# Each image's attention scores go through memory on a queue of its own, and the last residual is added by TensorE in the projection's bank

## The chip, the cores and the metric

The kernel runs on all 8 cores of one Trainium2 chip, two of the 16 images on each core, with no exchange between cores. The metric is the device time in microseconds of the slowest core.

## What is computed

A small vision tower: patch embedding, then two blocks of attention and feed-forward, 36 tokens an image, 256 features, 16 heads of 16 features. The change lies in the second block. Cut to what matters:

```
h = h + L0_ffn(layernorm(h))                      # res2 in the kernel
# second attention, causal, with relative positions
q, k, v = rope(x @ w_q.T) / 4, rope(x @ w_k.T), x @ w_v.T      # x = layernorm(h)
scores  = q @ k.T + einsum('bhqd,qkd->bhqk', q, rel)           # rel depends on k - q
attn    = softmax(where(causal, scores, -1e18))
ctx     = attn @ v + einsum('bhqk,qkd->bhqd', attn, rel)
h = h + ctx @ w_o.T                               # res3 in the kernel
# second feed-forward: dense product + top-2 of 8 low-rank experts
x = layernorm(h)
h = h + x @ base_w.T + base_b + 2 * sum_e softmax_top2(x @ router)_e * (x @ A_e) @ B_e
```

## The kernel before, in words

Every engine has an instruction stream written out by hand; semaphores (`wait_ge`, `then_inc`) set the order between them. An engine takes its own stream strictly in order, and that includes the transfers that it issues. SyncE (SP) and ScalarE (ACT) issue all transfers. All 72 tokens of a core (two images of 36) are worked together; where an image needs rows of its own, the second one begins at row 64 (`SLOT`), so a tile of both has 100 rows.

**Scores.** The term with the relative position depends on the distance k - q. PE makes it for all distances (L573), ACT and DVE scale it into `qr_sb` (L814, L1168; row = query, 36 distances x 16 heads). To shift each row by its query number it goes through memory: stored into `distance_scores` (`y_dram`) with a pitch of ZROW, read back with a pitch one key shorter (`ZROW - H`) into `rel`. The pure scores are also needed by distance, for the value term; they go the other way, from `s_sb` through `key_scores` (`z_dram`) into `zs`. In the kernel before, SP stores both images in one transfer of STORED = 112 rows of 2304 bytes (L329, L335); then each image's 36 rows are read back by a transfer of its own, image 0 by SP and image 1 by ACT (L292 for `rel`, L297 for `zs`).

**Softmax.** DVE adds `rel` to the scores (`sc`, L1193), takes each head's maximum (`top`, L1197) and shifts the second eight heads (L1200). PE turns keys onto rows: `turn_scores` (L632) and `turn_top` (L639) for the first eight heads, `turn` (L620) for the second; `less_top(c)` (L646) subtracts the maximum from the scores by distance; DVE then adds `zs` (`sz`, L1206), PE turns each half of `sz` (L620). ACT takes the exponentials (L827). `sum_keys` (L657) makes the denominators, `weigh_keys` and `weigh_distances` (L665, L672) the context in banks 6 and 7, DVE divides (`af`, L1215), PE projects (L698, `o1_sb`).

**Residual and router.** DVE adds `res2` to the projection in bank 5 and writes `res3` (L1218). From there PE turns `res3` into columns (L349), which ACT copies out (`xf`, L734); DVE takes mean and variance (L962, L963), ACT makes from them the reciprocal root through Ln and Exp (L841, L843); POOL adds the output bias (L949). PE makes router, first expert product and base product (`routed`, L711, three in a row), DVE the logits (L1226), the gate and the sum.

`keep_clock(b, n)` (L375) issues n products with zeros, 512 columns each, into bank b, ahead of waits of PE. An f32 product is recorded as two matmuls (two passes), a bf16 one or a transpose as one.

Of the kernel before, what the change touches and what calls it, by code (L numbers as in the profile page):

```python
# [14 lines left out]
ALU = mybir.AluOpType  # L15
# [8 lines left out]
L, D, H, E = 36, 256, 16, 16  # L24
# [28 lines left out]
W2_SUM, Q2_CUT = 400, 6  # L53
IN_HID = (0, 1, 2, 3, 6, 7, 4, 5)
WARM_REL, WARM_TOP = 10, 2
BANK_CTX, BANK_DEN, BANK_O1 = (6, 7), (0, 2), 5
EXPAND = EXPERTS * RANK
FA = EXPAND + EXPERTS
FFN = D + FA
# [30 lines left out]
def build(nc, x, tok_w, pos, cols, rows, qkv0_w, o0_w, w1, w2, qkv1_w, o1_w, ffn1_w, lora_b, out):  # L90
    ctx = ExitStack()
    with ctx:
        def sb(name, shape, dt=F32):
            return ctx.enter_context(nc.sbuf_tensor(name, shape, dt))
# [3 lines left out]
        def sem(name):  # L98
            if name not in sems:
                sems[name] = ctx.enter_context(nc.semaphore(name))  # L100
            return sems[name]
# [3 lines left out]
        def bank(b):  # L105
            return psum[:, b, :]
# [46 lines left out]
        ident, parity, mask8, causal = col("ident"), col("parity"), col("mask8"), col("causal")  # L153


        res1, res2, res3 = [sb(f"res{n}", [P, D]) for n in range(1, 4)]
        centred = [sb(f"centred{n}", [P, D]) for n in range(2)]
        stats = sb("stats", [P, 4, 6])
        mv = sb("mv", [P, 4, 2])
# [77 lines left out]
        def scratch_rows(dram, start, step, count, width):  # L237
            return bass.AP(dram.tensor, start, [[step, count], [1, width]])
# [10 lines left out]
        def img(i):  # L249
            return slice(i * L, (i + 1) * L)  # L250

        def slot(i):
            return slice(SLOT * i, SLOT * i + L)
# [26 lines left out]
        def pair_of(t, c, j):  # L280

            return t[0:G2, c * HC + 2 * j:c * HC + 2 * j + 2, :].rearrange("p a e -> p (a e)")

        def conv(m):

            return bank(1 + m)[:, 0:TOK] if m < MH - 1 else bank(0)[:, D:D + TOK]

        block = ctx.enter_context(nc.Block())

        def load_distances(queue, i):  # L290

            queue.dma_start(rel[slot(i)].rearrange("p k h -> p (k h)"),  # L292
                            scratch_rows(y_dram, SLOT * i * ZROW + (L - 1) * H, ZROW - H, L, L * H)).then_inc(sem("rel_in"), 16)

        def load_keys(queue, i):

            queue.dma_start(zs[slot(i)].rearrange("p r h -> p (r h)"),  # L297
                            scratch_rows(z_dram, SLOT * i * (ZROW - H), ZROW, L, L * H)).then_inc(sem("zs_in"), 16)

        @block.sync  # L300
        def _(sp):
# [4 lines left out]
            for a, z in TOKW_PARTS:  # L306
# [17 lines left out]
            load("bias_in", bias_sb[0:TOK, :], rows[0:1, D:].to_broadcast([TOK, D + FA]))  # L324


            sp.wait_ge(sem("y_filled"), 16)
            sp.wait_ge(sem("qr_ready"), PAIRS)
            sp.dma_start(scratch_rows(y_dram, 0, ZROW, STORED, L * H), qr_sb[0:STORED].rearrange("p r h -> p (r h)")).then_inc(sem("qr_stored"), 16)  # L329
            sp.wait_ge(sem("zeroed"), ZEROED["gaps"])  # L330
            sp.wait_ge(sem("qr_stored"), 16)
            load_distances(sp, 0)
            sp.wait_ge(sem("z_filled"), 16)
            sp.wait_ge(sem("s_ready"), 2 * KD)
            sp.dma_start(scratch_rows(z_dram, (L - 1) * H, ZROW - H, STORED, L * H), s_sb[0:STORED].rearrange("p k h -> p (k h)"))\  # L335
              .then_inc(sem("s_stored"), 16)
            sp.wait_ge(sem("s_stored"), 16)
            load_keys(sp, 0)

            sp.wait_ge(sem("y_ready"), KD)  # L340
# [4 lines left out]
        def _(pe):  # L345
# [26 lines left out]
            def keep_clock(b, n, added=False, width=512):  # L372

                for _ in range(n):
                    pe.matmul(bank(b)[:, 0:width], zero.to_broadcast([P, P]), zero.to_broadcast([P, width]), start=not added, stop=True,  # L375
                              skip_group_check=True)
# [272 lines left out]
            def strip(b, j, columns):  # L649

                return bank(b)[32 * j:32 * j + 32, columns]
# [9 lines left out]
            def weigh_keys(c):  # L661

                for i in range(NI):
                    for j in range(PAIRS):
                        pe.matmul(strip(BANK_CTX[c], j, img(i)), pair_of(v3[:, i], c, j), ptf[0:G2, c, j, i, 0:L], start=(i == 0), stop=False,  # L665
                                  skip_group_check=True)

            def weigh_distances(c):
# [9 lines left out]
            turn_scores()  # L678
            less_top(0)
            turn_top()  # L680
            keep_clock(2, WARM_TOP)
            less_top(1)
            pe.wait_ge(sem("shift_ready"), 1)
            turn("pt_full", 2, 1, sc)
            sum_keys(0)
            pe.wait_ge(sem("constant_made"), MADE["rel_value"])
            pe.wait_ge(sem("sz_ready"), 1)
            turn("zt_full", 4, 0, sz)
            sum_keys(1)
            pe.wait_ge(sem("sz_ready"), 2)  # L690
            turn("zt_full", 5, 1, sz)
            for c in range(KD):
                weigh_keys(c)
                weigh_distances(c)
            pe.wait_ge(sem("o1_in"), 16)
            for k in range(KD):
                pe.wait_ge(sem("af1_ready"), k + 1)
                last = pe.matmul(bank(BANK_O1)[0:TOK, 0:D], af[1][:, k, :], o1_sb[:, k, :], start=(k == 0), stop=(k == KD - 1))  # L698
            last.then_inc(sem("o1_full"), 1)
            keep_clock(4, WARM_NORM - 1)  # L700


            pe.wait_ge(sem("res3_ready"), 1)
            columns("xt3_full", 3, res3, TOK, TOK)
            keep_clock(4, 2)
            pe.wait_ge(sem("xf3_ready"), 1)

# [10 lines left out]
            pe.transpose(bank(3)[:, 0:TOK], gate[0:TOK].rearrange("p e r -> p (e r)"), ident[0:TOK, 0:TOK]).then_inc(sem("gt_full"), 1)  # L718
            pe.wait_ge(sem("lorab_in"), 16)
            pe.wait_ge(sem("wf_ready"), 1)  # L720
            for c in range(KD):
                pe.matmul(bank(6 + c)[0:TOK, 0:P], waxf[:, :], lorab_sb[:, c * P:(c + 1) * P], start=True, stop=True)\
                    .then_inc(sem("fb_full"), 1)

        @block.scalar
        def _(act):
# [85 lines left out]
            act.wait_ge(sem("qr_full"), 1)  # L812
            for j in range(QR_ON_ACT):
                nc.scalar.activation(pair_columns(j), pair_distances(j), ACT.Copy, scale=root_of_row).then_inc(sem("qr_ready"), 1)  # L814
            act.wait_ge(sem("s1_full"), 1)
            for c in range(KD):
                nc.scalar.activation(two_pairs(s_sb, c, 0), pair_scores(c)[:, 0:2], ACT.Copy, scale=root_of_row).then_inc(sem("s_ready"), 1)
            act.wait_ge(sem("zeroed"), ZEROED["gaps"])
            act.wait_ge(sem("qr_stored"), 16)
            load_distances(act, 1)  # L820
            table("natural_log_exp_and_others")
            act.wait_ge(sem("s_stored"), 16)
            load_keys(act, 1)

            def exponentials(dst, b):
# [24 lines left out]
        def _(pool):  # L850
# [83 lines left out]
            for k in range(KD):  # L934
# [8 lines left out]
            pool.wait_ge(sem("slot_roots_ready"), 1)  # L943
            pool.tensor_scalar(slot_less[0:ROWS, 0:ROWS], neg_ident[0:ROWS, 0:ROWS], slot_roots[0:ROWS, 0:1], 1.0, ALU.mult, ALU.mult)\
                .then_inc(sem("slot_less_ready"), 1)

            pool.wait_ge(sem("bias_in"), 16)
            pool.wait_ge(sem("res3_ready"), 1)
            pool.tensor_tensor(res3_bias[0:TOK, :], res3[0:TOK, :], bias_sb[0:TOK, 0:D], ALU.add).then_inc(sem("res3_bias_ready"), 1)  # L949

        @block.vector
        def _(dve):
# [262 lines left out]
                dve.scalar_tensor_tensor(out=af[1][:, c, :], in0=rden1[:, c, :], scalar=1.0 / DEN_EPS, in1=bank(BANK_CTX[c])[:, 0:TOK],  # L1215
                                         op0=ALU.min, op1=ALU.mult).then_inc(sem("af1_ready"), 1)
            dve.wait_ge(sem("o1_full"), 1)
            dve.tensor_tensor(res3[0:TOK, :], bank(BANK_O1)[0:TOK, 0:D], res2[0:TOK, :], ALU.add).then_inc(sem("res3_ready"), 1)  # L1218
            dve.wait_ge(sem("res3_ready"), 1)


            moments(3, res3)
            dve.wait_ge(sem("bias_in"), 16)
            dve.wait_ge(sem("router_full"), 1)
            dve.wait_ge(sem("rstd3_ready"), 1)
            link(dve.scalar_tensor_tensor(out=logit[0:TOK, :], in0=bank(0)[0:TOK, 0:EXPERTS], scalar=rstd[0:TOK, 3:4],  # L1226
# [115 lines left out]
```

## Time and profile before

| | us |
|---|---|
| median of 3 runs (lowest, highest) | 60.89 (60.5, 61.27) |
| the profiled execution, its own time | 61.19 |
| its slowest core, first to last instruction (core 7) | 59.5 |
| its fastest core (core 0) | 58.1 |
| busy on core 7: PE, DVE, POOL, ACT | 52.5, 32.3, 25.1, 22.9 |

The profiled execution took 1.7 us more than the span of its slowest core, and 0.3 us more than the median. PE's busy time holds 59 products with zeros (18.1 us), so it is no measure of its work. Times in rows are microseconds from the start of the core's span.

### The profile page before, as it was taken

How to read it: one execution, taken by the hardware profiler on the slowest of the kernel's cores; microseconds unless marked ns; L12 is line 12 of the kernel's file. 1: busy time of each engine (PE TensorE's matmuls, PEld its weight loads, DVE VectorE, ACT ScalarE, POOL GpSimd, SP SyncE). 2: the span in 40 equal slices, each digit the busy share in tenths (PEclk: the TensorE clock that was granted, in tenths of full speed). 3: DMA queues.
4: the chain of work that ended last, by engine and by line, in shares of the span. 5: the costliest groups of instructions: out<-in, count | busy, mean ns of one | idle time of the engine just before them, and what ended most of it. 6: DMA issues, size and time to landing. Idle time of an engine off the chain costs nothing.

```text
span 59.5 us, 1306 instructions; the slowest of 8 cores (58.1 to 59.5 us)
## 1 busy us (share of the span) xinstructions
PE 52.5 (88%) x474; PEld 31.5 (53%) x474; DVE 32.3 (54%) x117; ACT 22.9 (38%) x48; POOL 25.1 (42%) x66
## 2 busy tenths in 40 slices
PE   4999999999999799799796999987997999999520
PEld 1331455369656434679152579935644857638200
DVE  0000000746866497599949776695508959363850
ACT  0350000111959238888939530223810246225000
POOL 4998966709995599439970003500000000040000
PEclk9999999999999999999999999999999999999995
DMA  0698999899999988211000000014261400000001
GB/s 0 154 222 146 269 304 284 169 179 379 420 408 287 318 324 243 101 57 50 33 0 11 0 0 0 0 40 133 40 217 39 105 12 0 0 0 11 0 0 50
DMA packets 3529, 7.44 MB, mean 125 GB/s; under 512 B 395, under 2 KB 1473, under 8 KB 3522
## 3 DMA queue, kind: packets, MB, share of 16 engines
q1 hardware_dynamic: 3372, 7.14, 40.7%
q10 hardware_dynamic: 150, 0.21, 1.4%
q8 instruction: 4, 0.07, 0.5%
q14 instruction: 3, 0.02, 0.1%
HBM read 6.44 MB, written 0.91 MB: 124 GB/s over the span
## 4 chain that ended last, share of the span: by engine, by line
PE 64%; DVE 19%; DMA 5%; issue 4%; ACT 2%; DVEq 1%
PE psum L375 17%; PE psum L356 6%; DMA rel<-distance_scores 5%; PE psum L402 5%; PE psum L620 2%; PE psum L413 2%; PE psum L450 2%; PE psum L477 2%; DVE tap L1072 2%; PE psum L540 2%; PE psum L438 2%; PE psum L698 2%; PE psum L646 2%; PE psum L632 1%; PE psum L573 1%
## 5 line engine op out<-in xcount | busy, mean ns | idle before, releaser
L375 PE MATMUL psum<-const-float32-0.0 128*128 128x512 bf16 (+1 forms) x59 | 18.1, 429 | 0.8 <-PEq L1333 0.8
L375 PEld LDWEIGHTS psum<-const-float32-0.0 128*128 128x128 bf16 x59 | 6.1, 110 | 7.8 <-issue 4.3
L949 POOL TENSOR_TENSOR res_bias<-res,bias_sb 72x256 f32<-72x256 f32 x1 | 0.7, 718 | 14.4 <-DVE res L1218 14.4
L962 DVE BATCH_NORM_STATS2 stats<-psum 72x6 f32<-72x256 f32 x2 | 0.9, 428 | 10.5 <-PE psum L402 9.7
L738 ACT ACT_TABLE_LOAD x4 | 5.1, 1283 | 2.7 <-issue 2.7
L729 ACT ACTIVATE roots<-mv,eps_col 72x1 f32<-72x1 f32 x3 | 0.9, 292 | 8.8 <-DVE mv L963 8.8
L402 PE MATMUL psum<-tokw_sb,x_sb 128*72 128x256 f32 x12 | 3.1, 384 | 0.0
L930 POOL TENSOR_SCALAR w_sb<-w_sb,winv 128x1024 f32<-128x1024 f32 x2 | 2.2, 1118 | 1.9 <-DVE winv L998 1.8
L750 ACT ACTIVATE w_abs<-w_sb 128x1024 bf16<-128x1024 f32 x2 | 2.1, 1058 | 2.1 <-DMA w_sb<-in_w 2.0
L935 POOL COPY x<-xf_scaled 128x144 f32<-128x144 f32 x2 | 0.6, 306 | 5.4 <-DVE xf_scaled L1129 5.4
L925 POOL TENSOR_SCALAR w_sb<-w_sb,winv 128x1024 f32<-128x1024 f32 x2 | 2.2, 1118 | 1.4 <-DVE winv L998 1.4
L1193 DVE SCALAR_TENSOR_TENSOR sc<-psum,slot_roots,rel 100x288 f32<-100x288 f32 x2 | 1.4, 692 | 2.3 <-DMA rel<-distance_scores 2.3
L743 ACT ACTIVATE w2t<-w_sb 128x1024 bf16<-128x1024 f32 x2 | 2.1, 1049 | 1.0 <-POOL w_sb L931 1.0
L402 PEld LDWEIGHTS psum<-tokw_sb,x_sb 128*72 128x72 f32 x12 | 1.6, 143 | 1.4 <-issue 0.6
L783 ACT ACTIVATE psum<-g,cols_sb 128x72 f32<-128x72 f32 x6 | 2.1, 403 | 0.4 <-DVE g L1053 0.4
L931 POOL TENSOR_SCALAR w_sb<-w_sb 128x1024 f32<-128x1024 f32 x2 | 2.1, 1039 | 0.2
L926 POOL TENSOR_SCALAR w_sb<-w_sb 128x1024 f32<-128x1024 f32 x2 | 2.1, 1039 | 0.2
L750 ACT ACTIVATE w2t<-w_sb 128x1024 bf16<-128x1024 f32 x2 | 2.1, 1060 | 0.0
L592 PE MATMUL psum<-qkv_sb,x 128*72 128x256 f32 x8 | 2.1, 387 | 0.0
L734 ACT COPY xf<-psum 128x144 f32<-128x144 f32 x3 | 0.8, 280 | 3.1 <-PE psum L349 2.7
L514 PE MATMUL psum<-g,tap_before 128*128 128x72 f32 x10 | 2.0, 277 | 0.0
L356 PE MATMUL psum<-xs,qkv_sb 128*128 128x72 f32 x16 | 2.0, 275 | 0.0
(227 smaller groups left out, 119.4 us busy)
## 6 DMA issues: line engine op xcount, KB each, us to landing
w_sb<-in_w SPq DMA_DIRECT2D x4, 512.0 KB, 10.0
qkv_sb<-in_qkv_w SPq DMA_DIRECT2D x1, 768.0 KB, 12.9
tokw_sb<-in_tok_w SPq DMA_DIRECT2D x2, 256.0 KB, 5.4
qkv_sb<-in_qkv_w SPq DMA_DIRECT2D x1, 512.0 KB, 7.5
o_sb<-in_o_w SPq DMA_DIRECT2D x2, 256.0 KB, 12.9
ffn_sb<-in_ffn_w SPq DMA_DIRECT2D x1, 392.0 KB, 13.1
tokw_sb<-in_tok_w SPq DMA_DIRECT2D x2, 128.0 KB, 4.4
qkv_sb<-in_qkv_w SPq DMA_DIRECT2D x1, 256.0 KB, 7.7
```

What stands on the lines that cost most here:

```text
L356: last = pe.matmul(bank(b)[:, at:at + TOK], w[:, k, col0:col0 + P], src[k], start=(k == 0), stop=(k == KD - 1), skip_group_check=True)
L375: pe.matmul(bank(b)[:, 0:width], zero.to_broadcast([P, P]), zero.to_broadcast([P, width]), start=not added, stop=True, skip_group_check=True)
L402: last = pe.matmul(bank(0)[0:TOK, 0:D], x_sb[:, k, :], tokw_sb[:, k, :], start=False, stop=(k == KP - 1), skip_group_check=True)
L592: last = pe.matmul(bank(2 * i)[0:G2, 0:D], x3[:, k, i, :], qkv1_sb[:, k, 2 * D:3 * D], start=(k == 0), stop=(k == KD - 1), skip_group_chec ...
L738: nc.scalar.preload_act_table_set(func)
L743: nc.scalar.activation(wt, w, ACT.Copy, bias=-ROUND).then_inc(sem(ready), 1)
L750: nc.scalar.activation(wt, w, ACT.Abs, accum_out=wabs[:, n:n + 1]).then_inc(sem("wabs_ready"), 1)
L783: nc.scalar.activation(conv(m).rearrange("p (i q) -> p i q", q=L), g[:, m, :, 1:L + 1], ACT.Identity, scale=cw[:, 3 * m + 1:3 * m + 2], bi ...
L925: link(pool.tensor_scalar(w, w, winv[:, 0:1], CODE, ALU.mult, ALU.add))
L926: pool.tensor_scalar(w, w, CODE + 1.0, CODE - 1.0, ALU.min, ALU.max).then_inc(sem("w1clip_ready"), 1)
L930: link(pool.tensor_scalar(part, part, winv[:, 1:2], ROUND, ALU.mult, ALU.add))
L931: pool.tensor_scalar(part, part, ROUND + 1.0, ROUND - 1.0, ALU.min, ALU.max).then_inc(sem("w2clip_ready"), 1)
```

## The change

- `store_distances` and `store_keys` store one image's 36 rows instead of 112 rows with both. SP stores and reads back image 0, ACT image 1. ACT's order becomes: its two `qr_sb` copies, store distances, wait for that store, read back distances, its two `s_sb` copies, store keys, the load of the table for the exponentials, wait for the store, read back keys, `top_keys`. Before, ACT did its `s_sb` copies ahead of its first read back and stored nothing.
- On PE the turn of the second eight heads comes straight behind `turn_top`, then `less_top(1)`, two products with zeros, a new product that puts `res2` (by the identity) into `third`, the upper half of bank 6, then both `sum_keys`, then both turns of `sz`.
- The projection adds onto `third` (L698's product). Behind it a second projection, turned: for each half of the features the product of `res2` with the identity and two products of `o1_sb` and `af`, 6 f32 products in all, straight into the columns that ACT copies. The add on DVE, the tile `res3` and the transposes of it are gone; mean and variance are read from `third`.
- The 3 products with zeros that stood before the transposes and the 2 behind them now both stand behind the turned projection and ahead of the router's product.
- The bias is added on DVE behind the variance, not on POOL.

```diff
-BANK_CTX, BANK_DEN, BANK_O1 = (6, 7), (0, 2), 5
+BANK_CTX, BANK_DEN, BANK_O1 = (6, 7), (0, 2), 6
+        third = bank(BANK_O1)[:, D:2 * D]
+        def store_distances(queue, i):
+            queue.wait_ge(sem("y_filled"), 16)
+            queue.wait_ge(sem("qr_ready"), PAIRS)
+            queue.dma_start(scratch_rows(y_dram, SLOT * i * ZROW, ZROW, L, L * H), qr_sb[slot(i)].rearrange("p r h -> p (r h)"))\
+                 .then_inc(sem(f"qr{i}_stored"), 16)
         def load_distances(queue, i):
+            queue.wait_ge(sem("zeroed"), ZEROED["gaps"])
+            queue.wait_ge(sem(f"qr{i}_stored"), 16)
             queue.dma_start(rel[slot(i)] ...
+        def store_keys(queue, i):
+            queue.wait_ge(sem("z_filled"), 16)
+            queue.wait_ge(sem("s_ready"), 2 * KD)
+            queue.dma_start(scratch_rows(z_dram, SLOT * i * (ZROW - H) + (L - 1) * H, ZROW - H, L, L * H),
+                            s_sb[slot(i)].rearrange("p k h -> p (k h)")).then_inc(sem(f"s{i}_stored"), 16)
         def load_keys(queue, i):
+            queue.wait_ge(sem(f"s{i}_stored"), 16)
...
-            sp.dma_start(scratch_rows(y_dram, 0, ZROW, STORED, L * H), qr_sb[0:STORED] ...
+            store_distances(sp, 0)
             load_distances(sp, 0)
-            sp.dma_start(scratch_rows(z_dram, (L - 1) * H, ZROW - H, STORED, L * H), s_sb[0:STORED] ...
+            store_keys(sp, 0)
             load_keys(sp, 0)
...
             turn_scores()
             less_top(0)
             turn_top()
-            keep_clock(2, WARM_TOP)
-            less_top(1)
             pe.wait_ge(sem("shift_ready"), 1)
             turn("pt_full", 2, 1, sc)
-            sum_keys(0)
+            less_top(1)
+            keep_clock(BANK_O1, WARM_TOP)
+            pe.matmul(third[0:TOK], ident[0:TOK, 0:TOK], res2[0:TOK, :], start=False, stop=False, skip_group_check=True)
+            for c in range(KD):
+                sum_keys(c)
             pe.wait_ge(sem("constant_made"), MADE["rel_value"])
-            pe.wait_ge(sem("sz_ready"), 1)
-            turn("zt_full", 4, 0, sz)
-            sum_keys(1)
-            pe.wait_ge(sem("sz_ready"), 2)
-            turn("zt_full", 5, 1, sz)
+            for c in range(KD):
+                pe.wait_ge(sem("sz_ready"), c + 1)
+                turn("zt_full", 4 + c, c, sz)
...
-                last = pe.matmul(bank(BANK_O1)[0:TOK, 0:D], af[1][:, k, :], o1_sb[:, k, :], start=(k == 0), stop=(k == KD - 1))
+                last = pe.matmul(third[0:TOK], af[1][:, k, :], o1_sb[:, k, :], start=False, stop=(k == KD - 1), skip_group_check=True)
             last.then_inc(sem("o1_full"), 1)
+            for c in range(KD):
+                features = slice(c * P, (c + 1) * P)
+                turned = bank(3)[:, c * TOK:(c + 1) * TOK]
+                pe.matmul(turned, res2[0:TOK, features], ident[0:TOK, 0:TOK], start=(c == 0), stop=False, skip_group_check=True)
+                for k in range(KD):
+                    last = pe.matmul(turned, o1_sb[:, k, features], af[1][:, k, :], start=False, stop=(k == KD - 1), skip_group_check=True)
+            last.then_inc(sem("xt3_full"), 1)
             keep_clock(4, WARM_NORM - 1)
-            pe.wait_ge(sem("res3_ready"), 1)
-            columns("xt3_full", 3, res3, TOK, TOK)
             keep_clock(4, 2)
             pe.wait_ge(sem("xf3_ready"), 1)
...
                 nc.scalar.activation(pair_columns(j), pair_distances(j), ACT.Copy, scale=root_of_row).then_inc(sem("qr_ready"), 1)
+            store_distances(act, 1)
+            load_distances(act, 1)
             act.wait_ge(sem("s1_full"), 1)
             for c in range(KD):
                 nc.scalar.activation(two_pairs(s_sb, c, 0), pair_scores(c)[:, 0:2], ACT.Copy, scale=root_of_row).then_inc(sem("s_ready"), 1)
-            act.wait_ge(sem("zeroed"), ZEROED["gaps"])
-            act.wait_ge(sem("qr_stored"), 16)
-            load_distances(act, 1)
+            store_keys(act, 1)
             table("natural_log_exp_and_others")
-            act.wait_ge(sem("s_stored"), 16)
             load_keys(act, 1)
...
-            pool.tensor_tensor(res3_bias[0:TOK, :], res3[0:TOK, :], bias_sb[0:TOK, 0:D], ALU.add).then_inc(sem("res3_bias_ready"), 1)
...
             dve.wait_ge(sem("o1_full"), 1)
-            dve.tensor_tensor(res3[0:TOK, :], bank(BANK_O1)[0:TOK, 0:D], res2[0:TOK, :], ALU.add).then_inc(sem("res3_ready"), 1)
-            dve.wait_ge(sem("res3_ready"), 1)
-            moments(3, res3)
+            moments(3, third)
             dve.wait_ge(sem("bias_in"), 16)
+            dve.tensor_tensor(res3_bias[0:TOK, :], third[0:TOK], bias_sb[0:TOK, 0:D], ALU.add).then_inc(sem("res3_bias_ready"), 1)
```

## Rows read from the trace of the kernel before

**Rows 1.** Spans and granted clock of the cores: core, us, clock.

```profile
core 4: 59.1 us, clock 0.990
...
core 7: 59.5 us, clock 0.986
```

**Rows 2.** The chain of waits of core 7: start us, us, what.

```profile
45.60 0.88 PE psum L632 x8
...
50.42 0.51 ACT pstf L827
...
51.30 1.01 PE psum L698 x4
```

**Rows 3.** Timeline of core 7, transfers and who uses them: start, us, engine.

```profile
39.13 0.33 SPq L329 DMA_DIRECT2D distance_scores<-qr_sb  x1
...
41.13 0.79 ACT L817 ACTIVATE s_sb<-psum,slot_roots 100x144 f32<-100x144 f32 x2 [2.10 <-PE psum L607]
...
41.75 0.31 ACTq L292 DMA_DIRECT2D rel<-distance_scores  x1
...
42.13 1.15 SPq L335 DMA_DIRECT2D key_scores<-s_sb  x1
...
44.77 0.69 DVE L1193 SCALAR_TENSOR_TENSOR sc<-psum,slot_roots,rel 100x288 f32<-100x288 f32 x1 [2.26 <-DMA rel<-distance_scores]
...
45.71 0.32 ACTq L297 DMA_DIRECT2D zs<-key_scores  x1
...
46.07 0.44 ACT L831 ACTIVATE top_keys<-top 100x288 f32<-100x288 f32 x1 [2.69 <-DVE top L1197]
...
48.22 1.31 DVE L1206 SCALAR_TENSOR_TENSOR sz<-psum,slot_roots,zs 100x288 f32<-100x288 f32 x2 [0.69 <-DMA zs<-key_scores]
```

**Rows 4.** The waits of SP's queue, core 7: us in total, times, longest.

```profile
SPq L331 <- DMA distance_scores<-qr_sb: 2.2, 1, 2.2
SPq L92 <- DMA out_tower<-y: 1.4, 1, 1.4
```

**Rows 5.** Timeline of core 7, PE from the scores to the weighing.

```profile
46.80 0.85 PE L639 MATMUL psum<-neg_ident,top_keys 100*72 100x100 f32 x8
47.07 0.46 DVE L1200 TENSOR_TENSOR sc<-sc,top 100x288 f32<-100x288 f32 x1
...
47.49 0.60 PE L375 MATMUL psum<-const-float32-0.0 128*128 128x512 bf16 x2
...
49.11 0.54 PE L620 MATMUL psum<-cols_sb,sz 100*72 100x100 f32 x4
...
50.31 0.34 PE L665 MATMUL psum<-ptf,v 72*32 72x36 f32 x16
```

**Rows 6.** Timeline of core 7, from the projection to the output.

```profile
51.23 1.08 PE L698 MATMUL psum<-o_sb,af 128*72 128x256 f32 x4
...
52.15 0.81 PE L375 MATMUL psum<-const-float32-0.0 128*128 128x512 bf16 x3
52.35 0.42 DVE L1218 TENSOR_TENSOR res<-psum,res 72x256 f32<-72x256 f32 x1 [0.76 <-PE psum L698]
...
52.83 0.34 PE L349 MATMUL psum<-cols_sb,res 72*128 72x72 f32 x2
...
53.21 0.28 ACT L734 COPY xf<-psum 128x144 f32<-128x144 f32 x1 [2.29 <-PE psum L349]
...
53.55 0.42 PE L711 MATMUL psum<-ffn_sb,xf 128*72 128x8 f32 x4
53.81 0.20 ACT L843 ACTIVATE roots<-roots 72x1 f32<-72x1 f32 x1
...
54.19 0.22 DVE L1226 SCALAR_TENSOR_TENSOR logit<-psum,roots,bias_sb 72x8 f32<-72x8 f32 x1 [0.74 <-ACT roots L843]
...
57.41 0.32 SPq L341 DMA_DIRECT2D out_tower<-y  x1
```

**Rows 7.** Timeline of core 7, products of a 128x128 f32 stationary with 72 columns.

```profile
35.81 1.09 PE L356 MATMUL psum<-xf,qkv_sb 128*128 128x72 f32 x8
```

More of the change, by code:

```diff
@@ L153, in build @@
         ident, parity, mask8, causal = col("ident"), col("parity"), col("mask8"), col("causal")
-        res1, res2, res3 = [sb(f"res{n}", [P, D]) for n in range(1, 4)]
+        res1, res2 = [sb(f"res{n}", [P, D]) for n in range(1, 3)]
         centred = [sb(f"centred{n}", [P, D]) for n in range(2)]
@@ L324, in _ @@
             load("bias_in", bias_sb[0:TOK, :], rows[0:1, D:].to_broadcast([TOK, D + FA]))
[L327 to L331, printed above, removed]
-            load_distances(sp, 0)
[L333 to L337, printed above, removed]
+            store_distances(sp, 0)
+            load_distances(sp, 0)
+            store_keys(sp, 0)
             load_keys(sp, 0)
@@ L664, in weigh_keys @@
                     for j in range(PAIRS):
-                        pe.matmul(strip(BANK_CTX[c], j, img(i)), pair_of(v3[:, i], c, j), ptf[0:G2, c, j, i, 0:L], start=(i == 0), stop=False,
+                        pe.matmul(strip(BANK_CTX[c], j, img(i)), pair_of(v3[:, i], c, j), ptf[0:G2, c, j, i, 0:L], start=(i == 0 and BANK_CTX[c] != BANK_O1), stop=False,
                                   skip_group_check=True)
@@ L720, in _ @@
             pe.wait_ge(sem("wf_ready"), 1)
+            pe.wait_ge(sem("res3_bias_ready"), 1)
             for c in range(KD):
@@ L945, in _ @@
                 .then_inc(sem("slot_less_ready"), 1)
-            pool.wait_ge(sem("bias_in"), 16)
-            pool.wait_ge(sem("res3_ready"), 1)
-            pool.tensor_tensor(res3_bias[0:TOK, :], res3[0:TOK, :], bias_sb[0:TOK, 0:D], ALU.add).then_inc(sem("res3_bias_ready"), 1)
         @block.vector
```

## Prediction

> **What bounds the kernel now.** I read the spans first: core 7 sets the time with 59.5 us, core 4 follows with 59.1, so a gain that only core 7 has is worth 0.4 us at most [rows 1]. The clock is full nearly everywhere (0.986 and 0.990) and explains nothing [rows 1]. Then the chain of waits from 39 us on. It has three stretches that the change touches: the way of the distance scores through memory, which the timeline shows better, PE from 45.60 until the last exponential at 50.42, and what follows from the projection at 51.30 [rows 2]. The timeline gives each its members. On the way through memory SP issues the store at 39.13 and waits 2.2 us behind its 0.33 us of issuing [rows 3, 4]; the reads go out at 41.75 and DVE begins the sum at 44.77 [rows 3]. Between 45.60 and the weighing at 50.31, 4.71 us, no row of PE carries an idle time: it is a queue of small products [rows 2, 5]. The keys' way ends at 48.22, when DVE begins `sz` [rows 3]; the first half of `sz` is done 0.65 us later and PE turns it at 49.11, so that way has a slack of 0.2 [rows 5].
>
> **The store of distances.** Removed: one transfer of 112 rows, 252 KB, from issue to landing 0.33 + 2.2 = about 2.6 us (39.13 to 41.75) [rows 3, 4]. Added: two of 36 rows, 81 KB each, at once. Nearest row on the small side: the output's 72 KB land 0.32 + 1.4 = 1.7 us after issue [rows 4, 6]. The two together bring 162 KB, halfway between 72 and 252, so by size 2.15 us, a gain of 0.45; ends: 0 (both queues share what moves the data) and 0.9 (as short as the output). I take 0.3, nearer the 252 KB row, because the rows stay as long and all go at once.
>
> The Trainium skill, page "DMA: Bandwidth & Descriptors", section "Why a DMA increments its semaphore by 16 and not by 1", says that a transfer runs on the largest number of engines up to 16 that divides its rows: 16 for 112 rows, 7 rows each, and 12 for 36, so 3 rows each and, as both transfers take the lowest-numbered, 6 rows on each of 12. By it the busiest engine moves 6 rows in place of 7, and the gain would be some 0.2 us (an estimate), the sum 0.1 us higher. Its section "Issuing engines are not separate DMA queues" speaks against the change too: a second queue saves only issue time, which here is 0.33 us.
>
> **The read back.** On core 7 it took 3.02 us (41.75 to 44.77) [rows 3], with the 252 KB store of keys issued 0.4 us after it; the keys' own read, of the same size and with nothing beside it, took 2.5 (45.71 to 48.22) [rows 3]. After the change the store of keys goes out later relative to the reads (below) and is smaller. I take 2.6, a gain of 0.4 on core 7; ends 0 and 0.5. Together `sc` starts 0.7 us earlier, at about 44.1.
>
> **ACT's queue.** ACT now stands in a wait for its own store before it may do its half of `s_sb`. Queued behind: its two copies (0.79 us), the store of keys, the table load, the read of keys, `top_keys`. The store lands about 41.4, the read's issue takes 0.31, so the copies run 41.8 to 42.6 and not 41.13 to 41.92 [rows 3]; both queues' stores of keys wait for them and go out at about 42.65, where SP's went at 42.13. That store took 3.57 us to 45.70, of which 1.15 was issuing, long because the reads of `rel` had gone out just before (other issues take 0.3) [rows 3]. Later and smaller I expect it 2.6 us: landed at 45.25. Then ACT issues the read until 45.55 and makes `top_keys` until 46.05. PE wants it, by the old spacing, 1.20 us behind its first product (46.80 against 45.60) [rows 2, 5], at 44.9 + 1.2 = 46.1. So it just fits; I book 0.1 us. `zs` lands at 47.8, `sz` is done 0.7 and 1.4 us later, 48.5 and 49.2, ahead of PE (below).
>
> **The softmax stretch on PE.** The same products in another order, which costs nothing by itself as PE works through them without a gap, and one more: `res2` into `third`, two passes of 256 columns, half of the projection's four that take 1.01 us in the chain [rows 2], less the end of the pipeline: 0.45. Its cover would be a wait of PE; there is none in this stretch, so it counts in full. The turn of the second heads now follows `turn_top` directly. It needs the shifted scores, ready at 47.53, and PE would be there at 47.49 [rows 5]: a stall of 0.1. The two turns of `sz` come back to back, 0.47 us apart where one exponential takes 0.51 [rows 2]: 0.05. Sum +0.6 (ends: 0.3, 0.9). PE reaches the weighing 5.3 us after it starts, and asks for `sz` 4.4 us after, 49.3: the keys' way is hidden by 0.8 us.
>
> **Projection to logits.** Before: the projection's last pass is off PE's front at 52.15 (the zeros start), DVE adds 52.35 to 52.77, PE turns from 52.83, ACT copies at 53.21, the router starts at 53.55, DVE's logits at 54.19, released by the router's end at 53.97 (53.55 + 0.42) and the root at 54.01 (53.81 + 0.20) almost together [rows 6]. After: the turned projection is 12 passes. Eight of the same form (128x128 stationary, 72 columns) take 1.09 us [rows 7], less 0.17 for the pipeline's end, 0.115 each; 12 make 1.35. They begin at 52.15 (old times) with nothing between, and the last is off at 53.5, its result there at 53.65; the transposes' was there at 53.17. So the columns come 0.5 us later: the add and two hand-overs that go (1.0 us) are less than the passes that come. The root does not gain from the earlier variance either: on ACT it stands behind the copy of the columns, 53.7 to 53.98, so it is ready at 54.5. Then the zeros. Three used to fill the wait for the add, two the wait for the copy. Now all five follow the turned projection; at 0.81 us for three and 0.60 for two, the third costs 0.21 [rows 5, 6], five take 1.07 us, and the router starts at 53.5 + 1.07 = 54.55, though its input is there at 54.0. That is 1.0 us later than 53.55, its end at 54.95 is later than the root, and the logits start at 55.15 to 55.2. All behind it (gate, sum, output) hangs on the logits, and ax and base products keep their place behind the router, so all shift by 1.0. Ends: +0.4 if a pass takes half as long (the router then starts at 53.9), +1.2. The bias on DVE (0.42, as the add on DVE) lies in the wait for the router; if that cover went it would cost 0.4. POOL's add was on no path.
>
> **Sum**, on core 7: -0.3 -0.4 +0.1 +0.6 +1.0 = +1.0 us, 60.5 us. Core 4 gains less on the read and comes to about the same. The profiled execution stands 1.7 us over its span and 0.3 over the median: 62.2 in its terms, 61.9 as a median, +1.7%.
>
> **Rivals.**
> (a) *ACT's queue becomes the bound* (slower by over 2%). If the store of keys takes as long as before, 3.3 to 3.6 us, it lands at 46.1, ACT issues the read and makes `top_keys` until 46.9, PE waits 0.8 us for it, and everything behind shifts: 62.6. It decides as soon as the store takes more than 2.7 us. For: SP's 1.15 us of issuing [rows 3]; against: the smaller size and the 0.8 us more between the reads and it.
> (b) *The tail costs little or nothing*: the passes run at half the time or the zeros at the end are swallowed; +0.1 to +0.4 in place of +1.0, 61.0. With the store at its short end too, 60.4; below 59.7 (2%) nothing adds up. Against: the passes' own rate in this kernel [rows 7].
> (c) *The split does nothing*: both stores share the engines, landing stays at 2.6 us and the read at its length; 62.5.
>
> **How the numbers follow.** Forecast 0.5, alone 61.3 to 62.4; (a) 0.2; (b) 0.2; (c) 0.1. About 2% (1.2 us) is what a measurement of this kernel can tell from no change: 59.7 and 62.1 are the bounds. Slower by over 2%: a third of the forecast's chance (0.17), most of (a) (0.16) and half of (c) (0.05), 0.38. Faster by over 2%: a quarter of (b) and little else, 0.07. Within: 0.55. The range reaches from (b) with a partly shorter store, 60.7, to beyond (a), 62.9.
>
> **What the changed profile would show.** Right: `rel` used about 0.7 us earlier behind `qr_sb`; ACT's `s_sb` after its read's issue; no idle PE in the softmax but about 5.3 us from first turn to weighing; about 1.35 us of turned projection; five zeros after it, ending later than ACT's copy; logits about 3.0 us after the projection's last pass leaves PE's front, in place of 2.0. Wrong: the router starting right at the copy's end, PE idle before `turn_top` (then (a)), the store's landing unchanged (then (c)), or PE waiting for `sz`, which would give the keys' way weight that I deny it.

## The result, and the profile after

The changed kernel takes 62.04 us (median of 4 runs, 61.85 to 62.25) against 61.05 of the kernel before on the same chip (60.5 to 61.27): ratio 1.0166, 95% interval 1.0111 to 1.0222. It is slower, by 1.0 us; whether by more than 2% the interval leaves open. The profiled execution took 61.86 us, 0.67 more than that of before. Here and below, medians and ratios leave out the few executions in which one die of the chip ran slower at a lower clock.

The spans of the changed kernel (core, us, clock), of the cores shown in [rows 1] and of core 0, which had 58.1 us before:

```profile
core 0: 59.5 us, clock 1.000
...
core 4: 60.0 us, clock 1.000
...
core 7: 60.1 us, clock 1.000
```

Core 7 lost only 0.6 us of span, core 4 0.9 and core 0 1.4; over all eight the median of the spans went from 58.7 to 59.6. The clock is at its higher level on these cores throughout. Before, the granted clock of cores 4 and 7 was 1.00 up to 57.5 us and fell to 0.50 only from 58 us on, behind the last work of every engine, so none of the loss is the clock's.

The way through memory on core 7, from the timeline (start us, us, engine), to be read beside [rows 3]:

```profile
39.17 0.34 ACTq L296 DMA_DIRECT2D distance_scores<-qr_sb  x1
39.18 0.31 SPq L296 DMA_DIRECT2D distance_scores<-qr_sb  x1
...
41.25 0.29 SPq L303 DMA_DIRECT2D rel<-distance_scores  x1
41.54 0.30 ACTq L303 DMA_DIRECT2D rel<-distance_scores  x1
...
41.89 0.78 ACT L834 ACTIVATE s_sb<-psum,slot_roots 100x144 f32<-100x144 f32 x2 [2.81 <-DMA distance_scores<-qr_sb]
...
42.76 0.31 ACTq L310 DMA_DIRECT2D key_scores<-s_sb  x1
...
44.21 0.69 DVE L1203 SCALAR_TENSOR_TENSOR sc<-psum,slot_roots,rel 100x288 f32<-100x288 f32 x1 [1.66 <-DMA rel<-distance_scores]
...
45.03 0.30 ACTq L316 DMA_DIRECT2D zs<-key_scores  x1
...
45.42 0.44 ACT L845 ACTIVATE top_keys<-top 100x288 f32<-100x288 f32 x1 [1.04 <-DVE top L1207]
```

SP's read goes out 2.07 us after its store's issue, ACT's 2.37, though ACT issued its store first; behind the one store of 112 rows it was 2.6. ACT's copies into `s_sb` run 0.76 us later than before and name the store as what they waited for. The keys are nevertheless back earlier: their stores need 2.1 to 2.3 us in place of 3.57, and the 1.15 us of issuing is 0.3. `top_keys` is ready at 45.86, 0.4 us ahead of its first use at 46.26.

The softmax stretch on core 7, the same view, to be read beside [rows 2, 5]:

```profile
45.09 0.85 PE L643 MATMUL psum<-cols_sb,sc 100*72 100x100 f32 x8
...
46.26 0.85 PE L650 MATMUL psum<-neg_ident,top_keys 100*72 100x100 f32 x8
...
47.03 0.54 PE L631 MATMUL psum<-cols_sb,sc 100*72 100x100 f32 x4
...
48.33 0.60 PE L696 MATMUL psum<-res,cols_sb 72*72 72x256 f32 x2
...
48.85 0.46 PE L668 MATMUL psum<-ptf,pair_mask 72*32 72x72 f32 x16
...
49.24 0.88 PE L631 MATMUL psum<-cols_sb,sz 100*72 100x100 f32 x8
...
49.82 0.89 ACT L841 ACTIVATE pstf<-psum 72x400 f32<-72x400 f32 x2 [1.71 <-PE psum L631]
...
50.05 0.34 PE L676 MATMUL psum<-ptf,v 72*32 72x36 f32 x16
...
50.77 0.23 DVE L1225 SCALAR_TENSOR_TENSOR af<-rden,psum 128x72 f32<-128x72 f32 x1 [0.45 <-PE psum L683]
```

From the first turn to the weighing PE takes 4.96 us in place of 4.71. L696 is the new product. From the weighing to the projection it takes 1.10 in place of 0.92: both exponentials of `sz` now run one behind the other just ahead of their use, where the first had been done early.

From the projection on, beside [rows 6]:

```profile
51.15 1.06 PE L709 MATMUL psum<-o_sb,af 128*72 128x256 f32 x4
...
52.04 0.34 PE L714 MATMUL psum<-cols_sb,res 72*128 72x72 f32 x2
...
52.88 0.61 PE L716 MATMUL psum<-af,o_sb 128*128 128x72 f32 x4
...
53.33 1.25 PE L386 MATMUL psum<-const-float32-0.0 128*128 128x512 bf16 x5
53.53 0.28 ACT L749 COPY xf<-psum 128x144 f32<-128x144 f32 x1 [2.82 <-PE psum L716]
...
54.03 0.20 ACT L857 ACTIVATE roots<-roots 72x1 f32<-72x1 f32 x1
54.20 0.49 PEld L725 LDWEIGHTS psum<-ffn_sb,xf 128*72 128x72 f32 x4
54.42 0.36 PE L725 MATMUL psum<-ffn_sb,xf 128*72 128x8 f32 x4
...
54.83 0.22 DVE L1233 SCALAR_TENSOR_TENSOR logit<-psum,roots,bias_sb 72x8 f32<-72x8 f32 x1 [1.49 <-PE psum L725]
...
58.04 0.31 SPq L352 DMA_DIRECT2D out_tower<-y  x1
```

The router's input is ready at 53.81 and the root at 54.23, but PE is in its five zeros until 54.4; the logits now wait for PE where [rows 6] named ACT's root. The chain of waits of core 7 (start us, us, what) says the same. Before:

```profile
53.61 0.37 PE psum L711 x4
...
54.19 0.23 DVE logit L1226
```

After, the zeros stand in it as the largest piece of this stretch:

```profile
52.38 0.45 PE psum L716 x4
52.83 0.22 PE psum L714 x2
53.05 0.45 PE psum L716 x4
53.49 1.09 PE psum L386 x5
54.58 0.22 PE psum L725 x4
...
54.83 0.23 DVE logit L1233
```

### The profile page after: what moved, and what is told of

Its sections match the earlier page's. It is cut to its first block, busy times and chain, and to the rows that moved or that the text cites. A ratio compares the mean times of both kernels' runs of the same rounds, so it can differ in the third digit from the quotient of the medians.

```text
span 60.1 us, 1332 instructions; the slowest of 8 cores (58.9 to 60.1 us)
## 1 busy us (share of the span) xinstructions
PE 53.6 (89%) x486; PEld 33.2 (55%) x486; DVE 32.4 (54%) x117; ACT 22.5 (37%) x48; POOL 24.3 (40%) x65
## 4 chain that ended last, share of the span: by engine, by line
PE 73%; DVE 18%; issue 3%; DVEq 1%; ACT 1%
PE psum L386 21%; PE psum L367 6%; PE psum L413 5%; PE psum L603 3%; PE psum L424 2%; PE psum L631 2%; PE psum L461 2%; PE psum L488 2%; PE psum L709 2%; DVE tap L1082 2%; PE psum L551 2%; PE psum L449 2%; PE psum L657 2%; PE psum L623 2%; PE psum L405 2%
## 5 line engine op out<-in xcount | busy, mean ns | idle before, releaser
L367 PEld LDWEIGHTS psum<-xs,qkv_sb 128*128 128x128 f32 x16 | 1.9, 191 | 0.1
```

Of the source, the lines that this page charges most:

```text
L367: last = pe.matmul(bank(b)[:, at:at + TOK], w[:, k, col0:col0 + P], src[k], start=(k == 0), stop=(k == KD - 1), skip_group_check=True)
```

## Experiments

Each kernel was timed against the kernel before on one chip. The table has, for every profile, the distance between the starts of the named instructions, read from the timelines of all eight cores and taken as the median over them: from the store's issue on SP to the read's issue on SP and on ACT; from the store to `sc`; from PE's first turn to the weighing; on to the projection; on to the logits. From the logits to the output it is 3.21 or 3.22 us in every one. The four kernels with the same one store of distances (before, e2, e4, e7) have 5.26 to 5.59 in "to sc", so a difference of 0.2 or 0.3 us between two rows of that column shows nothing by itself.

```
kernel                       read SP  read ACT  to sc | turn-weigh  weigh-proj  proj-logits | ratio to before, 95%
before                         2.53     2.54    5.26  |   4.77        0.92        2.95      |
changed                        2.07     2.35    5.24  |   5.01        1.09        3.68      | 1.0166 [1.0111, 1.0222]
e1 split only                  2.06     2.34    5.33  |   4.71        0.92        2.95      | 0.9952 [0.9919, 0.9985]
e2 changed, no split           2.53     2.54    5.45  |   5.00        1.09        3.68      | 1.0237 [1.0188, 1.0287]
e3 changed, 2 zeros at end     2.06     2.34    5.27  |   5.01        1.09        3.20      | 1.0103 [1.0067, 1.0139]
e4 order only                  2.53     2.54    5.59  |   4.61        1.06        2.93      | 0.9989 [0.9956, 1.0023]
e5 residual early              2.06     2.35    5.25  |   4.27        1.00        3.23      | 0.9940 [0.9912, 0.9968]
e6 e5, 2 zeros, DVE copies     2.06     2.34    5.14  |   4.26        1.01        2.83      | 0.9888 [0.9843, 0.9934]
e7 e6, no split                2.54     2.54    5.39  |   4.55        0.92        2.86      | 0.9936 [0.9899, 0.9973]
e8 e1 without softmax zeros    2.07     2.34    5.16  |   4.28        0.93        2.95      | 0.9852 [0.9808, 0.9896]
e9 e6, old order               2.07     2.36    5.34  |   4.27        0.92        2.86      | 0.9872 [0.9833, 0.9912]
e10 e1, stores of 48 rows      2.25     2.51    5.35  |   4.72        0.92        2.95      | 0.9984 [0.9948, 1.0021]
e11 e1, SP stores both         1.90     2.35    5.17  |   4.71        0.92        2.95      | 0.9952 [0.9912, 0.9992]
e12 e6, ACT copies             2.06     2.35    5.29  |   4.28        1.00        2.75      | 0.9869 [0.9831, 0.9907]
```

**e1, the split alone.** The kernel before with `store_distances`, `store_keys` and ACT's new order.

```diff
+            store_distances(sp, 0)
             load_distances(sp, 0)
...
+            store_distances(act, 1)
+            load_distances(act, 1)
             act.wait_ge(sem("s1_full"), 1)
```

> The kernel before with one part of the change: each image's stores and reads on a queue of its own; softmax order and tail stay. Tail theory (the loss sits in the projection's tail and in the residual's product): within 0.3 us of the kernel before, since the first use of the scores came a median 5.25 us after the store's issue in the changed kernel and 5.26 before. Queue theory (ACT's wait for its own store, which moves its copies 0.7 us, costs the time): slower by 0.6 to 1.0 us.

60.78 us against 61.10, ratio 0.9952: slightly faster, 0.3 us. The queue theory falls: ACT's wait for its store costs nothing that anything waits for.

Part of the gain lies on the keys' way. In the kernel before, the first turn to the weighing takes 4.71 us on cores 4 and 7, but up to 5.23 on core 5, where ACT makes `top_keys` only when the store of keys has landed and PE then waits for `sz`:

```profile
45.02 0.44 ACT L831 ACTIVATE top_keys<-top 100x288 f32<-100x288 f32 x1 [2.59 <-DMA key_scores<-s_sb]
...
48.18 0.51 PE L620 MATMUL psum<-cols_sb,sz 100*72 100x100 f32 x4 [0.23 <-DVE sz L1206]
```

In e1 it is 4.68 to 4.71 on all eight cores.

**e2, everything but the split.** The changed kernel with SP's one store of 112 rows and ACT's old order.

```diff
-            store_distances(act, 1)
-            load_distances(act, 1)
             act.wait_ge(sem("s1_full"), 1)
...
+            act.wait_ge(sem("qr_stored"), 16)
+            load_distances(act, 1)
```

> The changed kernel with the stores and reads of the kernel before (one store of 112 rows by SP). Tail theory: as slow as the changed kernel, 0.8 to 1.2 us over the kernel before. Queue theory: as fast as the kernel before, within 0.3 us.

62.45 us against 61.10, ratio 1.0237, which is 1.35 us by the medians and 1.45 by the ratio: more than the 0.8 to 1.2 expected. The stretches of PE give 1.1 of it. All of the loss is in this rest; the split gives some 0.4 of it back (1.0237 to 1.0166), though the two intervals touch.

**e3, two zeros ahead of the router.**

```diff
-            keep_clock(4, WARM_NORM - 1)
             keep_clock(4, 2)
             pe.wait_ge(sem("xf3_ready"), 1)
```

> The changed kernel with 2 instead of 5 products with zeros between the turned projection and the router. Tail theory: the router starts when ACT's copy ends, 0.5 us earlier, so 0.4 to 0.6 us faster than the changed kernel, 0.3 to 0.6 us slower than the kernel before. If the zeros keep the clock up, the granted clock falls below 0.99 in the tail and half or more of that is lost.

61.61 us, ratio 1.0103: by the ratios 0.4 us faster than the changed kernel, by the stretch 0.48. The timeline of its core 4, with the router 0.05 us behind the end of ACT's copy:

```profile
53.47 0.60 PE L386 MATMUL psum<-const-float32-0.0 128*128 128x512 bf16 x2
53.67 0.28 ACT L748 COPY xf<-psum 128x144 f32<-128x144 f32 x1 [2.82 <-PE psum L716]
...
54.00 0.42 PE L724 MATMUL psum<-ffn_sb,xf 128*72 128x8 f32 x4
```

In the changed kernel's core 4 the copy starts at 53.45 and the router only at 54.34. The granted clock stayed at 0.999 or more on every core of the profile, so the three zeros kept nothing up.

**e4, the order of the softmax alone.**

```diff
             turn_top()
-            keep_clock(2, WARM_TOP)
-            less_top(1)
             pe.wait_ge(sem("shift_ready"), 1)
             turn("pt_full", 2, 1, sc)
+            less_top(1)
+            keep_clock(6, WARM_TOP)
```

The sums and the turns of `sz` stand in pairs, as in the change; there is no product of the residual.

> The kernel before with only the softmax's new order on PE (turn of the second heads straight behind the first's, both sums together, both turns of the scores by distance together), without the residual's product. Grouping theory (products of one kind in a row take less time on PE): 0.1 to 0.3 us faster than the kernel before. Rival (the order costs nothing and gains nothing, and the residual's product was cheaper than its two passes): within 0.1 us.

61.02 against 61.10, 0.9989: no difference that can be told, as the rival said. By the stretches both theories had a part: on its core 5 the paired products are cheaper for PE,

```profile
48.42 0.46 PE L657 MATMUL psum<-ptf,pair_mask 72*32 72x72 f32 x16
...
48.81 0.88 PE L620 MATMUL psum<-cols_sb,sz 100*72 100x100 f32 x8
...
49.62 0.34 PE L665 MATMUL psum<-ptf,v 72*32 72x36 f32 x16
...
50.72 1.05 PE L697 MATMUL psum<-o_sb,af 128*72 128x256 f32 x4
```

and first turn to weighing falls to 4.61, but weighing to projection rises to 1.06 by the late exponentials. Against this kernel the changed one has 0.43 us more in the two stretches (5.01 + 1.09 less 4.61 + 1.06): that is the residual's product, for which the prediction counted 0.45.

**e5, the residual's products moved into the wait.** `third` and the turned residual are made while the distance scores are under way, in place of 4 of the 10 zeros there; the softmax's two zeros, which had cleared bank 6, go.

```diff
+            pe.wait_ge(sem("s_ready"), 2 * KD)
+            pe.matmul(bank(BANK_O1)[:, D:2 * D], ident[0:TOK, :], res2[0:TOK, :], start=True, stop=False, skip_group_check=True)
+            for c in range(KD):
+                pe.matmul(turned(c), res2[0:TOK, c * P:(c + 1) * P], ident[0:TOK, 0:TOK], start=False, stop=False, ...)
             pe.wait_ge(sem("v3_ready"), 1)
-            keep_clock(0, WARM_REL)
+            keep_clock(0, 6)
...
-            keep_clock(BANK_O1, WARM_TOP)
-            pe.matmul(third[0:TOK], ident[0:TOK, 0:TOK], res2[0:TOK, :], start=False, stop=False, skip_group_check=True)
```

> The changed kernel with the residual's products (token rows and turned, 6 passes) moved into the wait for the distance scores, in place of 4 of the 10 products with zeros there, and without the 2 zeros of the softmax, which the early product makes needless; the 5 zeros ahead of the router stay. Tail theory: from PE's first turn to the weighing 0.8 us shorter (4.2 in place of 5.0 us) less what then waits for the scores by distance, and from projection to logits 0.4 us shorter (3.3 in place of 3.7): 60.8 to 61.2 us, level with the kernel before. Rival (the softmax stretch is bound by the transfers, not by PE): less than 0.6 us faster than the changed kernel.

60.79 against 61.32, 0.9940: even under the kernel before. 0.74 us came off the softmax stretch (the product and the two zeros) and 0.45 off the tail, near the 0.8 and 0.4 expected; PE was the bound. DVE's first sum now waits for these products too, and comes no later (5.25 after the store's issue).

**e6, and two zeros and VectorE's copy.**

```diff
             moments(3, third)
+            dve.wait_ge(sem("xt3_full"), 1)
+            dve.tensor_copy(xf[2][:, :, :].rearrange("p k n -> p (k n)"), bank(3)[:, HC * L:HC * L + 2 * TOK]).then_inc(...)
```

> The same with 2 instead of 5 zeros ahead of the router, and with the copy of the columns on VectorE behind the variance, so that ScalarE makes the root meanwhile. Tail theory: projection to logits 2.7 us (changed kernel 3.7, before 2.95), 60.1 to 60.5 us in all, 1 to 2% faster than the kernel before. Rival (the tail is bound by the mean and variance, not by PE): no faster than with the residual early alone.

60.44 against 61.32, 0.9888. On its slowest core, 3, the residual's six passes stand under the wait, the turned projection has 8 passes, and the two zeros end together with the copy (53.11 and 53.09):

```profile
42.78 0.60 PE L629 MATMUL psum<-res,cols_sb 72*128 72x256 f32 x2
...
43.22 0.56 PE L631 MATMUL psum<-cols_sb,res 72*128 72x72 f32 x4
...
51.67 1.01 PE L721 MATMUL psum<-af,o_sb 128*128 128x72 f32 x8
...
52.78 0.31 DVE L1234 COPY xf<-psum 128x144 f32<-128x144 f32 x1 [0.28 <-PE psum L721]
...
53.14 0.42 PE L729 MATMUL psum<-ffn_sb,xf 128*72 128x8 f32 x4
```

**e12, which of the two.** e6 with the copy back on ACT, ahead of the root.

```diff
-            dve.tensor_copy(xf[2][:, :, :] ...
+            nc.scalar.copy(xf[2][:, :, :] ...
```

> The kernel with early residual and 2 zeros ahead of the router, but with the copy of the columns on ScalarE as in the changed kernel (ScalarE then makes the root behind it). It parts the two edits that took projection to logits from 3.23 to 2.83 us. Theory that the zeros were nearly all of it: 2.85 to 2.9 us, since the router waits for the copy on either engine and the root is ready before the router's end. Rival (the root behind the copy is late): 3.0 us or more.

60.45 us, 0.9869; projection to logits 2.75, shorter than the 2.85 expected and shorter than with DVE's copy (2.83). Each of the two figures is the same within 0.01 us on all eight cores. So the zeros were all of the gain in this stretch, and VectorE's copy cost 0.08; the total times (60.44 and 60.45) can't tell the two kernels apart.

**e7, e6 without the split.** SP's one store of 112 rows and ACT's old order return, as in e2.

```diff
-            store_distances(act, 1)
-            load_distances(act, 1)
...
+            act.wait_ge(sem("qr_stored"), 16)
+            load_distances(act, 1)
```

> The kernel with early residual, 2 zeros and VectorE's copy, but with the one store of 112 rows of the kernel before. If the split is worth what it was beside the old tail, 0.3 to 0.4 us slower than with it; if the shorter softmax stretch lets the keys' way through memory be the bound (read back lands 0.3 us later without the split), 0.6 us or more.

60.80, 0.9936: 0.36 us slower than e6 by the medians, the lower of the two expectations; the intervals of the two ratios overlap. Part of the second shows too: the first turn to the weighing is 4.55 in the median (4.26 with the split) and over 4.4 on seven of the eight cores, so there the keys' way, with 2.5 us for the read behind a store that lands 3.4 after its issue, does hold PE up now.

**e8, the old tail, the split, no zeros in the softmax.**

```diff
             turn_top()
-            keep_clock(2, WARM_TOP)
             less_top(1)
```

> The kernel before with the split and without the 2 products with zeros of the softmax, all else as before. PE-bound theory (nothing covers work of PE in that stretch): first turn to weighing 4.3 in place of 4.7 us, 60.5 us in all, 0.4 us faster than with the split alone. Rival (a product more or less is hidden by waits for VectorE or the keys' read): within 0.15 us of the split alone.

60.22 against 61.32, 0.9852, where e1 had 0.9952. The chain of waits of its core 6, in which the second group of the maximum follows the turn without zeros between:

```profile
46.33 0.69 PE psum L648 x8
47.01 0.49 PE psum L655 x2
47.50 0.34 PE psum L629 x4
```

The 0.43 us of zeros are gone from the stretch one for one (4.71 to 4.28), though not on every core: it is 4.42 on core 3 and 4.70 on core 5.

**e9, e6 in the old order.** The sums and the turns of `sz` alternate again, too.

```diff
+            less_top(1)
             pe.wait_ge(sem("shift_ready"), 1)
             turn("pt_full", 2, 1, sc)
-            less_top(1)
```

> The kernel with early residual, 2 zeros ahead of the router and VectorE's copy, with PE's softmax order of the kernel before. From the stretches measured so far: first turn to weighing 4.28, weighing to projection 0.92 (the new order had 4.26 and 1.00), projection to logits 2.83. Theory that only PE's queue counts: 0.05 to 0.15 us faster than with the new order, 1.2 to 1.6% faster than the kernel before. Rival (the new order hides something elsewhere): 0.1 us or more slower than with it.

60.49 against 61.19, 0.9872. By stretches it is 0.05 us shorter than e6; the ratios' intervals overlap, so the time doesn't tell. e8, e9, e12 and e6 can't be told apart by these runs; each of them beats the kernel before by over 1%, and the changed one, by way of that, by 2.7 to 3.1%.

**e10, stores of 48 rows.** e1 with 48 rows in each store, of the distances and of the keys.

```diff
-            ... scratch_rows(y_dram, SLOT * i * ZROW, ZROW, L, L * H), qr_sb[slot(i)] ...
+            ... scratch_rows(y_dram, SLOT * i * ZROW, ZROW, 48, L * H), qr_sb[SLOT * i:SLOT * i + 48] ...
```

> The kernel before with the split alone, but each store brings 48 rows of an image's slot in place of 36 (110 KB in place of 81). By the Trainium skill's rule (page DMA: Bandwidth & Descriptors, the largest number of engines up to 16 that divides the rows) both have 3 rows an engine. Theory of rows per engine: the stores land as before, 2.06 us after issue on SP and 2.34 on ACT, within 0.05. Theory of size (0.9 us between 72 KB and 252 KB): 0.2 to 0.3 us later on each.

The reads go out at 2.25 and 2.51 us, 0.19 and 0.17 later than with 36 rows, nearly the 0.2 to 0.3 of the theory of size. No gain over the kernel before is left that can be told from none (0.9984), though the interval overlaps that of e1.

**e11, both stores from SP.** The same for the stores of keys.

```diff
             store_distances(sp, 0)
+            store_distances(sp, 1)
...
-            store_distances(act, 1)
```

> The kernel before with the split alone, but SP issues both images' stores, one behind the other; the reads stay on SP and ACT. Theory that the smaller stores are the gain and a second queue saves only issuing time: image 1's store lands 2.3 to 2.4 us after the first issue, as on ACT's queue, and the time is that of the split within 0.15 us. Rival (two queues move the two stores at once and one queue after the other): image 1's store lands at 2.6 us or later and the time is that of the kernel before.

0.9952, the same as with two queues. Its core 0:

```profile
38.70 0.72 SPq L294 DMA_DIRECT2D distance_scores<-qr_sb  x2
...
40.62 0.29 SPq L301 DMA_DIRECT2D rel<-distance_scores  x1
...
41.01 0.30 ACTq L301 DMA_DIRECT2D rel<-distance_scores  x1
```

The store of image 0 has landed 1.92 us after the first issue, that of image 1 2.31 (core 7: 1.88 and 2.39). The gain of the split is that of fewer rows; the second queue adds nothing that these runs show.

## Why the forecast held, and which steps did not

The forecast, 61.9 us and +1.7%, stands beside 62.04 and +1.66% [+1.1, +2.2]. The direction and the cause were the ones given: PE pays for the new passes and for the merged zeros. That the number is so close is in part luck, because two errors of the sum went against each other. Step by step, on core 7 of the two profiles:

- **Store, forecast -0.3:** measured -0.26, from SP's store to the later of the two reads (2.62 to 2.36). This step was right.
- **Read, forecast -0.4:** -0.35 on core 7, but not a gain of the change. Over the eight cores the read took 2.68 before and 2.89 after in the median. In the four profiles without the split single reads run from 2.49 to 3.18 us, in the eight that store 36 rows from each of two queues from 2.67 to 3.30. Core 7 of the profile before had one of the long ones by chance, and this step took chance for cause: the store of keys 0.4 us behind the read, blamed for the 3.02 us, follows at the same distance on core 5, whose read took 2.49.
- **ACT's queue, forecast +0.1:** 0. The stores of keys landed 2.1 to 2.3 us after their issue, not 2.6, so `top_keys` had 0.4 us to spare. Rival (a) never came near; e1 shows it by itself.
- **Softmax, forecast +0.6:** +0.43. The product cost what it was priced at, 0.45 (0.43 by e4). The order cost nothing in place of 0.15: the stall at the shifted scores is there (L631 starts 0.77 us behind L650, before the next product came 0.69 behind), but the paired products save PE as much as the late exponentials cost.
- **Tail, forecast +1.0:** +0.72 from projection to logits. The passes (1.29 us, forecast 1.35) and the zeros (1.09, forecast 1.07) were right, and the router starts 0.95 us later, counted from the projection. What failed is the step from there, "all shift by 1.0": from the router's start to the logits it fell from 0.64 to 0.41 us. By the two chains, 0.05 of this is the router's product itself (0.43 to 0.38 from its start to its end; its stationary loads now lie under the zeros, 54.20 ahead of 54.42), and 0.18 is what comes behind it (0.21 to 0.03). Before, the root (54.01) came just behind PE's result (53.98), and DVE began only 0.18 us after it; now the root has long been there and DVE starts 0.03 us behind PE. That the short gap comes from having one wait left in place of two is the likeliest reading; no run tests it alone.
- **Sum:** +0.54 by these rows for core 7 against +1.0 forecast, and its span rose by 0.6. Over the medians of all eight cores the stretches give -0.02 to `sc`, +0.24 to the weighing, +0.17 to the projection and +0.73 to the logits, +1.1 in all, near the 1.0 by which the time rose. So the two stretches of PE make the whole loss, and the way through memory gives next to nothing back, where the forecast had a loss of 1.6 on PE less a gain of 0.7 on that way, and 0.1 for ACT's queue. The prediction had core 4 "about the same" as core 7. The spans are 60.0 and 60.1, but for another reason: its read became 0.37 us longer, and its first store went out 0.52 us earlier (39.11 to 38.59), which the change does not touch.

Rival (b), a tail that costs nothing, fell with e3 and e5. Rival (c), a split that does nothing, was half right: the split gains 0.3 us in e1 and 0.36 beside the new tail in e7, where the forecast had 0.7. The median way to `sc` is 5.14 to 5.35 with it and 5.26 to 5.59 without, so about 0.2 of it is seen there. The keys' way gives a further part on single cores: it held PE up on core 5 before and on seven cores of e7. The prediction said that PE waiting for `sz` would give the keys' way a weight that it denied it; the changed kernel's profile doesn't show this wait, the profile of before does, on core 5 and not on the core 7 that was read.

Two rules of the Trainium skill, page "DMA: Bandwidth & Descriptors", were weighed in the prediction. e11 shows that one queue does as well as two; the section "Issuing engines are not separate DMA queues" says that a second one saves only the issuing, and the trace agrees. e10 shows stores of 48 rows landing 0.19 and 0.17 us later than those of 36. By the section "Why a DMA increments its semaphore by 16 and not by 1" each store puts 3 rows on an engine in either size, on 16 engines for 48 rows and on 12 for 36, so a count of rows on the busiest engine alone would give no difference. The measurement decides: something else counts as well, the whole size or the number of engines that take part, and e10 changes both at once.

## What to carry to other kernels

A product that replaces an add and a hand-over between engines must be priced by its passes, and it matters where it stands: the residual's six passes took 0.9 us while PE was full, and the same six under the wait for a transfer, in place of four zeros, cost none (e5). When an edit removes a wait, the filler that stood before it goes too: three zeros merged into the next group cost 0.4 us (e3), and two that had no wait to fill from the start cost 0.4 in the kernel before (e8). A transfer's length varies from core to core and from run to run: read it on all cores before counting a gain on the slowest. The same holds for slack: the slowest core had some on the keys' way, another core had none.

## What the runs showed of the hardware

- Of two equal stores issued 0.01 us apart on two queues, ACT's read behind it went out 0.3 us after SP's (2.35 and 2.06 us after the stores), although ACT had issued its store first. With both stores on SP (issuing both took 0.72 us) the second was confirmed 0.37 to 0.51 us behind the first (e11).
- Behind the store of 112 rows the read goes out 2.43 to 2.46 us after its issue on the even cores and 2.61 to 2.64 on the odd ones, in all four profiles that have it. Stores of 36 rows on two queues show no such difference (2.03 to 2.09 on SP), and with 48 rows it is the even cores that take longer (2.27 to 2.31 against 2.20 to 2.22).
- On PE, 16 products of the denominators in a row take 0.39 us in the chain, in two groups of 8 with others between 0.26 each.
